# Building the stacked score operands of two dense attentions with 0/1 matrices on TensorE

### What is the reference?

```python
# first dense attention
Xn = (X - mu) * rsqrt(var + LN_EPS) * ln_w + ln_b
Q, K, V = split(Xn @ W_in);  Q, K = _rope(Q), _rope(K)
probs = softmax(Q @ K^T / sqrt(Dh));  out = (probs @ V) @ W_out + X
# second dense attention
q, k, v = split(x @ W_in + b_in)
scores = where(causal, -inf, q @ k^T) / sqrt(D)
out = (softmax(scores) @ v) @ W_out + b_out
```

### Which lines change?

The copies are gone. Instead, for each unit and each pair of heads, two matmuls with a 0/1 matrix (`select`, 32 rows of the stage against 128 columns) place the high and the low part of the pair into a whole 128 x 512 bank of PSUM. ScalarE writes the bank into `st`, adding a column that is 1 in the rows of ones of k; in the causal attention VectorE writes half of the banks of the first four units. The 0/1 matrices and the column of ones are two new inputs, loaded at the start of `attend`; VectorE copies the matrices once. The memsets of `st` on GpSimd go away. Four units come before the first piece, each followed by the stack of the one before it; the projections of the other four, the values and their stacks are put into slots, one after every second piece. Those later units are read from PSUM by ScalarE and rotated, added and split on GpSimd; the values' bias is added by GpSimd too. The last unit's stack is formed in steps 2 and 3 of the exponentials. The extra matmuls that kept TensorE busy between the pieces (`keep_warm`) go away.

```diff
-    UNITS = [("k", 0, 0), ("k", 0, 1), ("q", 0, 0), ("q", 0, 1), ("v", 0, 0), ("v", 0, 1),
-             ("k", 1, 0), ("k", 1, 1), ("q", 1, 0), ("q", 1, 1)]
+    UNITS = [(kind, blk, half) for blk in range(2) for kind in (1, 0) for half in range(2)]
+    PROJECT_AT = {0: (4, 0), 1: (4, 1), 4: (5, 0), 5: (5, 1), 10: (6, 0), 11: (6, 1), 14: (7, 0), 15: (7, 1)}
+    VALUES_AT = {2: (0, 0), 3: (0, 1), 8: (1, 0), 9: (1, 1)}
+    SELECT_AT = {6: (4, 0), 7: (4, 1), 12: (5, 0), 13: (5, 1), 18: (6, 0), 19: (6, 1)}
+    SELECT_IN = {2: (7, 0), 3: (7, 1)}
...
         def _(sp):
-            for blk in range(2):
-                sp.wait_ge(low_ready, 4 * (blk + 1))
-                for h in range(8 * blk, 8 * blk + 8):
...
-                    for slot, (first, step) in enumerate(((QH, 1), (QL, 2), (QH, 2))):
-                        sp.dma_start(st[base + slot * DH:base + (slot + 1) * DH, h // 2, :, :].bitcast(F32),
-                                     stage[src, first:first + step + 1:step, :]).then_inc(stack_in[h // 2], 16)
+            sp.dma_start(select_from, d["select"]).then_inc(select_in, 16)
+            sp.dma_start(ones[:], d["ones"]).then_inc(select_in, 16)
...
         def _(pool):
-            for g in range(H // GROUP):
-                nc.gpsimd.memset(st[:, 2 * g:2 * g + 2, 1, :].bitcast(F32), 1.0).then_inc(ones_ready, 1)
...
+            def late_unit(i):
+                value = rotated[:, i % 2 * 2]
+                pool.wait_ge(copied, i - SOON + 1)
+                if not causal:
+                    nc.gpsimd.tensor_tensor(value, value, rope[:, 0, cols], ALU.mult).then_inc(turned, 1)
+                    nc.gpsimd.tensor_tensor(rotated[:, 1], rotated[:, 1], rope[:, 1, cols], ALU.mult).then_inc(turned, 1)
+                    pool.wait_ge(turned, 2 * (i - SOON + 1))
+                    nc.gpsimd.tensor_tensor(value, value, rotated[:, 1], ALU.add).then_inc(added, 1)
+                low(i, value)
...
         def _(pe):
+            def stack(i, pairs):
+                pe.wait_ge(low_ready, i + 1)
+                for part in range(2):
+                    for pair in pairs:
+                        rows_ = slice(pair * SLOT, (pair + 1) * SLOT)
+                        mm = nc.tensor.matmul(ps[:, bank_of("select", i * PAIRS + pair), :], select[rows_, kind, part, :],
+                                              STAGES[i][part][rows_, :], start=(part == 0), stop=(part == 1))
+                        if part:
+                            mm.then_inc(selected, 1)
...
-            for i in range(EARLY):
-                unit(i)
+            for i in range(SOON + 1):
+                if i < SOON:
+                    project(i, 0)
+                    project(i, 1)
+                if i >= 1:
+                    stack(i - 1, range(PAIRS))
             for e in range(DUE[0]):
-                if unit_after(e):
-                    unit(unit_after(e))
...
-                    keep_warm()
+                piece(e)
+                if e == TURN_AFTER:
+                    maxima(0)
+                at = slot_of(e)
+                if at in PROJECT_AT:
+                    project(*PROJECT_AT[at])
+                if at in VALUES_AT:
+                    values(*VALUES_AT[at])
+                if at in SELECT_AT:
+                    i, part = SELECT_AT[at]
+                    stack(i, (2 * part, 2 * part + 1))
...
         def _(act):
+            def place(i, pairs):
+                for pair in pairs:
+                    act.wait_ge(selected, i * PAIRS + pair + 1)
+                    nc.scalar.activation(st[:, blk * PAIRS + pair, kind, half * BANK:(half + 1) * BANK],
+                                         ps[:, bank_of("select", i * PAIRS + pair), :], ACT.Identity,
+                                         bias=ones[:, kind:kind + 1]).then_inc(placed, 1)
...
+            take_over(4)
+            take_values(0)
+            late_high(4)
+            take_over(5)
+            place(4, range(PAIRS))
+            take_values(1)
+            late_high(5)
+            take_over(6)
+            place(5, range(PAIRS))
+            late_high(6)
             maxima(0)
-            for p in range(H // 4, H // 2):
-                act.wait_ge(stack_in[p], 96)
+            take_over(7)
+            place(6, range(PAIRS))
```

More of the change, by code:

```diff
@@ L1502, in attend @@
 def attend(nc, sem, tag, a):
[L1504 to L1508, removed]
+    d, ps, ident, future, wp, bias_cols, bias_row, rope, arena, v, xp, context, causal = (
+        a[n] for n in ("d", "ps", "ident", "future", "wp", "bias_cols", "bias_row", "rope", "arena", "v", "xp", "context", "causal"))
+    proj_done, qk_read, copied, high_ready, low_ready, added, turned, v_ones, v_ready = (
+        sem(tag + n) for n in ("pj", "qkr", "cp", "hi", "lo", "ad", "tn", "vo", "v"))
+    select_in, select_ready, selected, placed, placed_too, v_read, v_done = (
+        sem(tag + n) for n in ("sli", "slr", "sl", "pl", "plt", "vr", "vd"))
     piece_done, piece_read, max_made, m_high, m_ready, m_turned, mT_ready, m_in = (
@@ L1516, in attend, with placed_by @@
     PROJ = 4
-    QL, QH, KH, KL = range(4)
     PROBS = 3 if causal else 2
     QK = 2 * D
-    UNITS = [("k", 0, 0), ("k", 0, 1), ("q", 0, 0), ("q", 0, 1), ("v", 0, 0), ("v", 0, 1),
-             ("k", 1, 0), ("k", 1, 1), ("q", 1, 0), ("q", 1, 1)]
-    EARLY = 6
+    UNITS = [(kind, blk, half) for blk in range(2) for kind in (1, 0) for half in range(2)]
+    SOON = len(UNITS) // 2
+    PAIRS = 4
+    PROJECT_AT = {0: (4, 0), 1: (4, 1), 4: (5, 0), 5: (5, 1), 10: (6, 0), 11: (6, 1), 14: (7, 0), 15: (7, 1)}
+    VALUES_AT = {2: (0, 0), 3: (0, 1), 8: (1, 0), 9: (1, 1)}
+    SELECT_AT = {6: (4, 0), 7: (4, 1), 12: (5, 0), 13: (5, 1), 18: (6, 0), 19: (6, 1)}
+    SELECT_IN = {2: (7, 0), 3: (7, 1)}
+    def placed_by(i, pair):
+        if causal and i < SOON and pair % 2:
+            return placed_too, i * PAIRS // 2 + pair // 2 + 1
+        return placed, (i * PAIRS // 2 + pair // 2 + 1 if causal and i < SOON else
+                        i * PAIRS + pair + 1 - (SOON * PAIRS // 2 if causal else 0))
     PARTS = [(g, n) for g in range(H // GROUP) for n in ((1, 0) if causal else (0, 1))]
@@ L1598, in on_diagonal, with slot_of, takes, project_takes @@
         return causal and j >= PER * n
[L1600 to L1610, removed]
-    for e in range(DUE[0]):
-        takes(("piece", e), e % EARLY_RING)
-    takes(("x", 0), OUT)
+    def slot_of(e):
+        return e // 2 if e % 2 else None
+    TURN_AFTER = LAST_PIECE[0] + 1
+    BANKS_OF, BEFORE, holder = {}, {}, {}
+    def takes(what, *banks):
+        BANKS_OF[what], BEFORE[what] = banks, [holder[bank] for bank in banks if bank in holder]
+        for bank in banks:
+            holder[bank] = what
+    def project_takes(i):
+        first = PROJ + 2 * (i % 2) if i < SOON else PROJ
+        takes(("unit", i), *range(first, first + (1 if causal else 2)))
+    for i in range(SOON + 1):
+        if i < SOON:
+            project_takes(i)
+        if i >= 1:
+            for pair in range(PAIRS):
+                takes(("select", (i - 1) * PAIRS + pair), pair)
+    early = 0
+    for e in range(DUE[0]):
+        takes(("piece", e), early % EARLY_RING)
+        early += 1
+        if e == TURN_AFTER:
+            takes(("x", 0), early % EARLY_RING)
+            early += 1
+        at = slot_of(e)
+        if at in PROJECT_AT and PROJECT_AT[at][1] == 0:
+            project_takes(PROJECT_AT[at][0])
+        if at in VALUES_AT and VALUES_AT[at][1] == 0:
+            takes(("values", VALUES_AT[at][0]), PROJ, PROJ + 1)
+        if at in SELECT_AT:
+            i, part = SELECT_AT[at]
+            for pair in (2 * part, 2 * part + 1):
+                takes(("select", i * PAIRS + pair), 6 + pair % 2)
+    takes(("out", 0), OUT)
     taken = 0
@@ L1626, in attend, with bank_of, released @@
             taken += 1
-    RELEASE = {"piece": piece_read, "st": exp_ready, "x": mT_ready, "t": o_read}
+    def bank_of(*what):
+        return BANKS_OF[what][0]
+    def released(kind, number):
+        if kind == "select":
+            return placed_by(number // PAIRS, number % PAIRS)
+        if kind == "unit":
+            if number < SOON:
+                return (low_ready if causal else qk_read), number + 1
+            return copied, number - SOON + 1
+        if kind == "values":
+            return v_read, number + 1
+        return {"piece": piece_read, "st": exp_ready, "x": mT_ready, "t": o_read}[kind], number + 1
     with (
@@ L1643, in attend @@
         block = ctx.enter_context(nc.Block())
-        stage = arena[:]
+        last = H // 2 - 1
+        wide = [st[:, last, 0, :], st[:, last - 1, 0, :]]
+        STAGES = [tuple(wide[i % 2][:, c * BANK:(c + 1) * BANK] for c in range(2)) for i in range(6)]
+        STAGES.append(tuple(w[:, BANK:2 * BANK] for w in wide))
+        STAGES.append(tuple(wp[0][:, k, 0:BANK] for k in range(2)))
         osb = own[:, 0].rearrange("p (n c) -> p n c", n=2)
```

(196 more changed lines are left out.)

71 lines of the change are left out of this document (30 added, 41 removed).

### Where does the old version spend its time?

One profiled execution on the slowest core, in us unless ns is written; L12 is line 12 of the kernel. 1 busy time (PEld: TensorE's weight loads), 2 busy tenths in 40 slices (PEclk: granted clock), 3 DMA queues, 4 the chain that ended last, 5 costly groups with the idle time before them and its releaser, 6 DMA issues. The chain is left out here.

```text
span 1574.1 us, 27301 instructions
## 1 busy us (share of the span) xinstructions
PE 1361.7 (87%) x9094; PEld 1010.9 (64%) x9094; DVE 994.5 (63%) x3032; ACT 838.1 (53%) x2498; POOL 472.5 (30%) x844
## 2 busy tenths in 40 slices
PE   2599999999999894996799999798797995999789
PEld 1488888888888781795444444586454863445467
DVE  4699999999999425425669994424266344677241
ACT  2388888888888401511037778343584410257731
POOL 3344444444444112345100000343121440023343
PEclk9799999999999996997759999899797997589999
DMA  4000010000000002100640000003000105400000
GB/s 172 1 31 16 15 30 15 20 25 15 29 17 2 1 0 85 68 1 5 90 66 2 2 2 2 1 1 98 0 2 3 39 4 83 75 2 3 2 1 27
DMA packets 23874, 41.56 MB, mean 26 GB/s; under 512 B 5200, under 2 KB 18272, under 8 KB 22880
## 3 DMA queue, kind: packets, MB, share of 16 engines
q1 hardware_dynamic: 23776, 40.29, 10.8%
HBM read 26.38 MB, written 1.05 MB: 17 GB/s over the span
## 5 line engine op out<-in xcount | busy, mean ns | idle before, releaser
L1960 ACT ACTIVATE arena<-ps 128x512 f32<-128x512 f32 (+3 forms) x384 | 184.4, 583 | 54.4 <-PE ps L1758 54.3
L1875 DVE TENSOR_REDUCE btlow<-ps 128x1 f32<-128x512 f32 x256 | 159.6, 683 | 34.0 <-PE ps L1749 33.9
L753 ACT ACTIVATE h_probs<-h_probs,h_recip 128x256 f32<-128x256 f32 (+1 forms) x256 | 107.8, 468 | 36.7 <-DVE h_recip L632 32.9
L683 POOL TENSOR_TENSOR xn<-xn,h_cross 128x128 f32<-128x128 f32 x128 | 65.6, 512 | 197.1 <-DVE h_cross L615 197.1
L613 DVE SCALAR_TENSOR_TENSOR xn<-h_qkv,h_rs,arena 128x128 f32<-128x128 f32 x256 | 107.6, 420 | 2.3 <-POOL h_rs L690 2.3
L1749 PE MATMUL ps<-btst 48*128 48x512 f32 x256 | 85.6, 479 | 14.0 <-DMA btst<-arena 7.9
L690 POOL TENSOR_TENSOR h_rs<-h_ms,a_power 128x2 f32<-128x2 f32 x128 | 90.6, 708 | 10.0
L538 PE MATMUL ps<-ident,h_probs 128*128 128x128 f32 x432 | 72.4, 283 | 18.5 <-ACT h_probs L753 17.7
L519 PE MATMUL ps<-a_wh,xl 128*128 128x384 f32 x256 | 83.4, 407 | 0.9 <-PEq L285 0.9
L744 ACT ACTIVATE xn<-h_qkv 128x128 f32<-128x128 f32 x256 | 78.8, 325 | 4.6 <-DVE h_qkv L604 4.6
L939 PE MATMUL ps<-xh,f_gul 128*128 128x512 f32 x224 | 72.2, 405 | 5.7 <-PEq L1981 2.4
(11 more groups left out here) (388 smaller groups left out, 3605.6 us busy)
## 6 DMA issues: line engine op xcount, KB each, us to landing
a_w<-in_wqkv SPq DMA_DIRECT2D x16, 384.0 KB, 3.2
btst<-arena SPq DMA_DIRECT2D x48, 128.0 KB, 4.4
ctst<-arena SPq DMA_DIRECT2D x48, 128.0 KB, 4.3
a_bias<-in_bqkv SPq DMA_DIRECT2D x16, 192.0 KB, 3.2
a_wo<-in_wo SPq DMA_DIRECT2D x1, 2048.0 KB, 11.7
f_raw<-in_w_gu SPq DMA_DIRECT2D x4, 512.0 KB, 9.8
i_gu<-in_wq_gu SPq DMA_DIRECT2D x1, 1408.0 KB, 6.0
arena<-in_b_win SPq DMA_DIRECT2D x1, 1280.0 KB, 7.0
```

Of the source, the lines that this page charges most:

```text
L753: ins = nc.scalar.activation(probs[:, m % 2, c0:c1], probs[:, m % 2, c0:c1], ACT.Copy, scale=recip[:, m % 2, j:j + 1])
L1875: nc.vector.tensor_reduce(tops[:, h, t, c:c + 1], scores, AX.X, ALU.max).then_inc(piece_read, 1)
L1960: nc.scalar.activation(probs[b % PROBS][:, e, c0:BANK], ps[:, BANK_OF["st", i], c0:BANK], ACT.Exp, scale=float(DH) ** -0.5).then_inc(exp_r ...
```

### What were the times without the change?

| what | value |
|---|---|
| median time | 1577.5 us |
| the profiled execution's own time | 1575.84 us |
| its span | 1574.1 us |
| PE / DVE / ACT / POOL busy | 87% / 63% / 53% / 30% |
| maximum of a 128x512 piece (L1875, DVE) | 683 ns, x256 |
| copies staging to `st` (L1667) | 2 x 48, 128 KB each, 4.4 and 4.3 us from issue to landing |
| first attention: first projection, first score piece, first transposed score at | 726.3, 754.1, 808.2 us |
| second attention: the same | 1286.35, 1305.82, 1360.78 us |

### What was expected?

Copies were taken to set the pace at both attentions' starts. Giving back 16 and 24 us, 2 more ahead of the pieces, less about 2 per attention for steps and some 2 for chains: about -36 us, 1541 us, range 1530 to 1556.

### What happened to the run time?

Run time went down by 1.4%.

The kernel after takes 1555.34 us (1554.86 to 1556.58, four runs) where the kernel before takes 1577.2 us: a ratio of 0.9864, with a 95% interval of 0.9848 to 0.9880, 21.9 us less. Timed once more beside another kernel, the same code took 1554.3 us against 1575.16 us, a ratio of 0.9861 (0.9835 to 0.9887). Its profiled execution took 1555.36 us, its span is 1553.8 us.

What follows compares the result with a forecast made beforehand.

Steps and rivals of the forecast that it cites:

- the copies, not an engine, set the pace: From first score piece to first transposed score, copies rather than engines set the time: 54.1 and 54.9 us.
- Ahead of the pieces: Before each attention's first score piece: some 26 us instead of 27.9, and 19 instead of 19.5 in the causal one.
- no gain there: Causal attention before its first score piece: 19 us instead of 19.5, counted as no gain.
- The stack: Forming one stack on TensorE: eight products, at most 1.9 us, from 0.46 us per pair of 512-column products.
- The slots: First score piece to first transposed score: TensorE work 35 and 28 us, about 38 and 31 in all, giving back 16 and 24.
- the small copies of the maxima would end the stretch: End of the stretch from first score piece to first transposed score: the small copies end it, at about 38 and 31 us.
- The 2 us that the sum had for imperfect chains between ScalarE and GpSimd: Loss term in the sum: imperfect chains between ScalarE and GpSimd cost some 2 us more.
- The steps: Exponential steps, TensorE nearly full: the last unit's stack and writes cost about 2 us in each attention.
- The other side: Start of each attention: later units' chains come late, TensorE stalls at half clock, 1600 us; chance of slower 0.03.
- Its second half: Start of each attention: TensorE stays at half clock and its work doubles to 70 and 56 us.

### Why was the prediction right in its direction, and what it mis-sized?

The forecast was 1541 us, with 1530 to 1556; 1555.34 us was measured, at the upper edge. The forecast gain was 36 us, the measured one 21.9. Below, the slots are the stretch from an attention's first score piece to its first transposed score, in which the new projections and stacks stand between the pieces, and the steps are the exponentials behind it, up to the last transposed score.

**Main cause of the outcome.** The prediction said that the copies, not an engine, set the pace at the start of both attentions. That holds: in the trace before, ScalarE stood 27.2 and 27.0 us waiting for copies; the 48 copies of the first attention were issued one behind the other from 744.8 to 804.2 us, the small copies of the maxima behind them, and the first transposed score began at 808.2; with the copies alone left out, the kernel before took 1525.55 us against 1574.76, 49 us less. The change removes these copies, and its trace has no such wait; the stretches from first piece to first transposed score fell from 54.1 to 46.6 and from 55.0 to 37.8 us. That it brings 22 us and not 49 is the price of the new way, about 28 us. Against the kernel before without its copies, the lead to the first piece is 7.0 and 1.0 us longer (25.3 where that one has 18.3), the slots are 3.4 and 10.3 us longer, with waits for PSUM banks and half clock in them, and the steps 4.4 and 2.3 us, with the stack left for them.

**Ahead of the pieces: forecast 26 and 19 us, measured 25.3 and 15.7.** The second (causal) attention gained 3.8 us where "no gain there" was said. The stack was over-priced: the prediction put at most 1.9 us for eight products, while the trace has 0.67 us from its start to that of the next projection (736.78 to 737.46). In the first attention that helped little, as TensorE waited in 7.3 of the 25.3 us. The four pairs of heads lie in four groups of 32 rows, and their products ran together: eight in a row in 0.74 us, where two full products take 0.63. The Trainium skill, "TensorEngine Tiling (Array Packing)", section "Key Properties", says that different tiles of the array can load weights and multiply in parallel. The trace agrees, by the 0.67 us for eight products.

**The slots: forecast 38 and 31 us, measured 46.6 and 37.8. This is the step that failed.** The prediction put TensorE's work between the first piece and the first transposed score at 35 and 28 us and three more for an imperfect match. Busy time was 39.0 and 30.8 us, as part of it ran at half clock (mean 0.87 and 0.82), and TensorE was idle in another 7.6 and 7.0 us. I had counted engine time and not banks (a bank is the part of PSUM that one product fills, and it can be filled again only after its reader is done): the second half of each stack needs the two banks that ScalarE is still reading (three waits of 1.0 us in the first attention), each projection behind the values needs the banks of these (two of 0.7 us), and the first transposed score needs the bank of the last piece (2.2 us). With the same work, but the halves of each stack one slot apart, the slots took 42.6 and 36.2 us and the kernel 1544.25 us against 1574.76 for the kernel before, a ratio of 0.9815 (0.9792 to 0.9839), where the kernel after has 0.9864. That the small copies of the maxima would end the stretch was wrong too: in the first attention VectorE's last four maxima did, at 798.7 us, and the first transposed score began at 798.86. The 2 us that the sum had for imperfect chains between ScalarE and GpSimd are not in the slots: no wait of TensorE there is for GpSimd.

**The steps: forecast 2 us more in each attention for the last unit's stack, measured 4.3 and 2.6.** With that stack left out, the steps took 175.1 and 123.6 us, 5.3 and 3.0 us less. The part that the forecast lacked is the clock. In the first attention it was at half for 12.8 us of the steps before and for 22.3 us after. A step at half clock took 4.1 us (815.85 to 819.95), at the full clock 2.66 (826.47 to 829.13), so the 9.5 us more at half clock are, as an estimate from these, 3.3 of the 4.3 us. With extra wide matmuls in all pauses, the first attention had no half clock in slots or steps, and its steps took 173.6 us with the stack in them. Why the stretch was longer is open: it was 11.9 us without the stack, but with the stack 22.3 and 18.7 us in two traces of the kernel after and 13.4 us with extra matmuls only ahead of the first pieces.

**The other side.** The prediction's way to a slower kernel, 1600 us, had the later units' chains over ScalarE and GpSimd come too late for their slots, and TensorE stay at half clock. They did not: in the first attention GpSimd ended its splits at 766.6, 778.8 and 788.0 us, and the stacks that need them began at 768.8, 781.0 and 792.1. Its second half, a clock that stays low, came true in part.

**The clock.** The traces show what TensorE did ahead of a fall. In the first attention, after 3.4 us of waiting (746.8 to 750.2) the clock was at half to 756 us; after 14 extra matmuls in that gap it stayed full. The Trainium skill, "TensorE: Matmul & The Clock Gate", section "What's actually happening", names the same two levels and says that activity releases the throttle. The filled gaps agree with it. The 22.3 us in which TensorE was busy without a break and the clock stayed at half do not; what ended them no run here shows, and the very same step of matmuls ran at half clock at 815.85 us and at full clock from 826.47 us on.

**Open.** About 3 us of the missing gain are in code between and behind the attentions that the change doesn't touch (303.9 in place of 302.0 us, and 90.5 in place of 89.4). They were not traced to a cause; over all the traces the first of these stretches varied from 300.6 to 304.6 us. Extra matmuls only in the gaps ahead of the first pieces gave 1546.34 us against 1554.3, with overlapping intervals, so it isn't settled as a gain.

### What carries over to other kernels?

When copies are replaced by work of engines, first time the kernel with the copies left out: here that is 49 us, and the difference to what the new way gets (22) is its price, stretch by stretch. Then count banks, not only busy time: where a producer comes back to a bank one slot after it filled it, it waits for the reader, and the order with other work in between took 4.0 and 1.6 us out of the slots of the two attentions without any new work, in a kernel that was some 7 us faster. Extra matmuls that hold the clock have to be priced stretch by stretch too. In all pauses of the first attention they made its slots 3.9 us longer and its steps 6.8 us shorter; in the second they made the slots 4.1 us longer, half clock came all the same and the steps took 7.1 us more, and the whole kernel lost (a ratio of 0.9913 to the kernel before, against 0.9864 without them).

### What was unexpected of the hardware?

- Eight products of 32 rows by 512 columns, in four groups of rows, took 0.67 us at the full clock; eight of 128 rows take about 1.9, as an estimate from two in 0.46, start to start. Four products of 32 rows in only two of the groups took 0.67 us as well (768.84 to 769.51).
- TensorE stayed at 1.2 GHz for 22.3 us while busy in all of them, and, in the kernel with extra matmuls in all pauses, for 31 us while busy in 30.5 (mean 0.52), behind a pause of 1.46 us in the second attention. At the start of the first attention's steps such a stretch was 11.9 to 22.6 us long in kernels that differ little.
- Two traces of the same code differ by 2.4 us in one stretch (46.6 and 49.0 us), and their half-clock stretches fall differently (at 784 to 787 us in one, at 771 to 778 in the other).
